# Two mixture layers of a 12-layer decoder: tokens sorted by expert and run as 128-slot tiles, in place of every expert on every token

**Profile.** One profiled execution on the slowest core, in us unless ns is written; L12 is line 12 of the kernel. 1 busy time (PEld: TensorE's weight loads), 2 busy tenths in 40 slices (PEclk: granted clock), 3 DMA queues, 4 the chain that ended last, 5 costly groups with the idle time before them and its releaser, 6 DMA issues.

```text
span 1732.9 us, 29604 instructions
## 1 busy us (share of the span) xinstructions
PE 1342.7 (77%) x11577; PEld 1107.5 (64%) x11577; DVE 1020.2 (59%) x2735; ACT 642.8 (37%) x1312; POOL 351.3 (20%) x481
## 2 busy tenths in 40 slices
PE   4546348797999886979898689899986979998552
PEld 2535226586977564969776468787764778876442
DVE  6685786646268556461876654439746553596711
ACT  2535345433513543344135442531544425215121
POOL 2020202201044022010530320016102200340213
PEclk8656568788999898989899879999988899999566
DMA  8000022000000200000020000000200000002043
GB/s 283 13 13 13 19 81 91 1 1 1 1 1 14 92 2 2 1 1 1 1 95 11 1 1 1 1 1 1 105 2 1 1 1 2 1 2 98 11 124 84
DMA packets 39145, 50.85 MB, mean 29 GB/s; under 512 B 14104, under 2 KB 34784, under 8 KB 37472
## 3 DMA queue, kind: packets, MB, share of 16 engines
q1 hardware_dynamic: 37984, 46.86, 8.2%
q0 software_dynamic: 1024, 2.10, 0.4%
HBM read 40.56 MB, written 8.39 MB: 28 GB/s over the span
## 4 chain that ended last, share of the span: by engine, by line
PE 64%; DVE 20%; ACT 7%; POOL 5%; issue 3%; DMA 1%; DVEq 0%; POOLq 0%; SPq 0%; ACTq 0%
PE psum L409 56%; PE psum L413 7%; DVE stats L1229 2%; POOL rstd L1978 2%; DVE soft L1615 2%; ACT mT L957 2%; DVE mx L1617 1%; ACT L947 1%; DVE mv L1233 1%; DVE xn L1239 1%; POOL sorted_dram L2091 1%; ACT soft L947 1%; POOL region_a L2094 1%; ACT t_b L973 1%; POOL soft L2024 1%
## 5 line engine op out<-in xcount | busy, mean ns | idle before, releaser
L1976 POOL TENSOR_TENSOR veps<-mv,eps 128x2 f32<-128x2 f32 (+1 forms) x92 | 19.0, 207 | 898.3 <-DVE mv L1233 898.1
L409 PE MATMUL psum<-xnT,wd 128*128 128x256 f32 x608 | 167.9, 429 | 4.6 <-DVE soft L1615 4.6
L947 ACT ACTIVATE soft<-soft 128x512 f32<-128x512 f32 (+1 forms) x146 | 88.7, 607 | 193.7 <-POOL soft L2024 171.6
L413 PE MATMUL psum<-consts,xn 128*128 128x128 f32 x160 | 46.1, 380 | 147.7 <-DVE xn L1239 147.6
L409 PEld LDWEIGHTS psum<-xnT,wd 128*128 128x128 f32 x608 | 124.6, 214 | 27.5 <-DVE soft L1615 7.8
L2024 POOL TENSOR_TENSOR soft<-soft,mx 128x512 f32<-128x512 f32 x96 | 100.1, 1043 | 198.1 <-DVE mx L1617 198.1
L951 ACT ACTIVATE region_c<-psum,vecs 128x256 f32<-128x256 f32 x256 | 108.0, 475 | 82.7 <-PE psum L409 81.2
L1634 DVE SCALAR_TENSOR_TENSOR xg<-psum,qT,xg 128x128 f32<-128x128 f32 x128 | 39.0, 347 | 163.4 <-PE psum L409 163.4
L413 PEld LDWEIGHTS psum<-consts,xn 128*128 128x128 f32 x160 | 25.6, 162 | 166.9 <-issue 155.4
L409 PE MATMUL psum<-xnT,region_b 128*128 128x256 f32 x512 | 129.4, 399 | 0.0
L413 PE MATMUL psum<-consts,soft 128*128 128x128 f32 (+1 forms) x568 | 93.8, 292 | 40.9 <-DVE soft L1434 15.3
(11 more groups left out here) (347 smaller groups left out, 2684.3 us busy)
## 6 DMA issues: line engine op xcount, KB each, us to landing
region_b<-e2a_dram SPq DMA_DIRECT2D x4, 2048.0 KB, 8.1
region_b<-e2b_dram SPq DMA_DIRECT2D x4, 2048.0 KB, 12.6
wd<-wd_dram SPq DMA_DIRECT2D x1, 4454.0 KB, 24.2
region_b<-e_dram SPq DMA_DIRECT2D x1, 4096.0 KB, 13.7
sorted_dram<-hpad SPq DMA_DIRECT2D x1, 3072.0 KB, 13.2
region_c<-sorted_dram SPq DMA_DIRECT2D x12, 256.0 KB, 3.7
y_sorted_dram<-region_a SPq DMA_DIRECT2D x12, 256.0 KB, 3.2
region_a<-e1v_dram SPq DMA_DIRECT2D x1, 2048.0 KB, 7.8
```

Source lines behind the costliest of these rows:

```text
L409: return nc.tensor.matmul(o, l, r, start=start, stop=stop)
L413: return nc.tensor.transpose(o, i, ident[0:n, 0:n])
L947: own.did(nc.scalar.activation(o, i, f, **k), sig_)
L1976: own.did(G.tensor_tensor(W.veps[:, :], W.mv[:, :, 1], eps_c[:, 0:W.T], ALU.add))
```

**Old kernel.**

- time, median of 3: 1732.23 us (1731.47 to 1739.39)
- the profiled execution: 1734.74 us, span 1732.9 us
- TensorE matmul busy: 1342.7 us, 77% of the span, 11577 instructions
- VectorE / ScalarE / GpSimd busy: 1020.2 / 642.8 / 351.3 us
- share of the chain that ended last: PE 64%, DVE 20%, ACT 7%, POOL 5%, DMA 1%
- moved by DMA: 50.85 MB, mean 29 GB/s
- mean granted TensorE clock: 0.846

**Reference program.**

```python
    def _moe(x, ln_w, ln_b, router_w, expert_wv, expert_proj):     # l1: E = 4, Dff = 512, one expert a token
        h = _layernorm(x, ln_w, ln_b)
        expert_idx = jnp.argmax(h @ router_w, axis=-1)
        out = jnp.zeros_like(x)
        for e in range(E):
            gate_raw, value = jnp.split(h @ expert_wv[e], 2, axis=-1)
            y = gate_raw * jax.nn.sigmoid(gate_raw) * value @ expert_proj[e]
            out = out + jnp.where((expert_idx == e)[..., None], y, 0.0)
        return out

    def _L2_ffn_ref(x, centroids, W1, b1, W2, b2):                # l2: E = 8, DFF = 512, two experts a token
        u = x.reshape(b * s, d)
        gates = jax.nn.sigmoid(u @ centroids.T)
        topk_vals, topk_idx = jax.lax.top_k(gates, TOP_K)
        mask = jnp.zeros_like(gates).at[jnp.arange(n)[:, None], topk_idx].set(topk_vals)
        gates = mask / jnp.sum(mask, axis=-1, keepdims=True)
        h = jax.nn.gelu(jnp.einsum('nd,edf->enf', u, W1) + b1[:, None, :], approximate=False)
        outs = jnp.einsum('enf,efd->end', h, W2) + b2[:, None, :]
        return jnp.einsum('ne,end->nd', gates, outs).reshape(b, s, d)

    x = x + _L1_ffn_ref(_layernorm(x), ...)     # attention, then _moe
    x = x + _L2_attn_ref(_layernorm(x), ...)
    x = x + _L2_xattn_ref(_layernorm(x), ctx, ...)
    x = x + _L2_ffn_ref(_layernorm(x), ...)
    x = x + _L3_attn_ref(_layernorm(x), ...)
```

**Modification.** The loop is split in three: l1 attention up to the l1 router for all four rounds (d1); l2 attention, cross-attention and the l2 gates for all four (d2); l3 attention and cross-attention (d3). Between them the mixtures run once over all 2048 tokens. `route` counts the tokens of each expert and gives every token a slot, with each expert's slots rounded up to whole tiles of 128; GpSimd scatters the normalised rows to DRAM with indirect DMAs (16 for l1, 32 for l2); SyncE reads the slots back, and for each tile, 19 for l1 and 39 for l2, it fetches the weights of the tile's expert (128 rows of 1536 or 1028 floats) into one of four buffers, at an address that it reads from a table. Each tile's result is stored to DRAM and the rows are gathered (16 or 32 indirect DMAs) before d2 or d3.

```diff
+SLOT_TILES1, SLOT_TILES2 = TILES + E1 - 1, 2 * TILES + E2 - 1
+EXP1, EXP2 = 2 * DFF1 + 4 * D, DFF2 + 4 * D + 4
+RING, AHEAD = 4, 2
...
+        exp_w = [region_a[:, EXP1 * i:EXP1 * (i + 1)] for i in range(RING)]
+        y_first, y_second = (region_a[:, 2048 * i:2048 * (i + 1)].rearrange("p (t d) -> p t d", t=TILES) for i in range(2))
...
+        slots_in = region_b[:, 0:SLOT_TILES2 * D].rearrange("p (t d) -> p t d", t=SLOT_TILES2)
+        slotsT = [region_b[:, 5120 + 128 * i:5248 + 128 * i] for i in range(RING)]
+        slot_y = [region_b[:, 5632 + 128 * i:5760 + 128 * i] for i in range(RING)]
+        gated = [region_b[:, 6144 + 512 * i:6656 + 512 * i] for i in range(AHEAD)]
+        hidden = [region_c[:, 512 * i:512 * i + 512] for i in range(AHEAD)]
...
                 yield
                 D_.wait_read(pe, g, (t, "xnT"))
                 token_rows(D_, g, (t, "router"), W.xnT, C["router"], E1)
-                wait_load(pe, "exp1", 0, 2)
-                def down(e, w):
-                    b = D_.claim(pe, g, (t, "down", e), "dve")
-                    for j in range(T2):
-                        for c in range(4):
-                            ins = mm(b[:, P * j:P * j + P], W.acts[:, e % 2, c, P * j:P * j + P], w[:, e, c, :],
-                                     c == 0, c == 3)
-                    D_.fill(g, (t, "down", e), ins)
-                for e in range(E1 + 1):
-                    if e < E1:
-                        for c in range(4):
-                            full(D_, g, (t, "gate", e, c), w1v_e[:, e, P * c:P * c + P], W.xnT, "act")
-                            full(D_, g, (t, "val", e, c), w1v_e[:, e, DFF1 + P * c:DFF1 + P * c + P], W.xnT, "dve")
-                    if e >= 1:
-                        D_.wait_read(pe, g, (t, "val", e - 1, 3))
-                        down(e - 1, w1p_e)
-                    yield
-                yield from single_head(D_, g, ("l2a", s), C["w2_qkv"], 4, XN, sig(("d_exp2", s), 1), W)
+                yield
+            def program_d2(g, s, W):
+                XN = stage("d2", "xn", s)
+                yield
+                yield from single_head(D_, g, ("l2a", s), C["w2_qkv"], 0, XN, sig(("d_exp2", s), 1), W)
...
-                wait_load(pe, "exp2", g, 2)
-                for e in range(E2 + 1):
-                    if e < E2:
-                        for c in range(4):
-                            full(D_, g, (t, "up", e, c), w2a_e[:, e, P * c:P * c + P], W.xnT, "act")
-                    if e >= 1:
-                        D_.wait_read(pe, g, (t, "up", e - 1, 3))
-                        down(e - 1, w2b_e)
...
+            def experts(name, tiles, ups):
+                def turned(k):
+                    b = R_.claim(pe, 0, (name, "xT", k), "act")
+                    i, g = slots_load(name, k)
+                    wait_load(pe, ("slots", i), g)
+                    R_.fill(0, (name, "xT", k), tr(b[:, 0:P], slots_in[:, k, :]))
+                def up(k):
+                    w = exp_w[k % RING]
+                    wait_load(pe, ("expert", k % RING), expert_load(name, k))
+                    R_.wait_read(pe, 0, (name, "xT", k))
+                    for i, (part, reader) in enumerate(ups):
+                        b = R_.claim(pe, 0, (name, part, k), reader)
+                        for c in range(4):
+                            o = DFF1 * i + P * c
+                            ins = mm(b[:, P * c:P * c + P], w[:, o:o + P], slotsT[k % RING])
+                        R_.fill(0, (name, part, k), ins)
+                def down(k):
+                    w = exp_w[k % RING]
+                    o = DFF1 * len(ups)
+                    R_.wait_read(pe, 0, (name, ups[-1][0], k))
+                    b = R_.claim(pe, 0, (name, "y", k), "dve")
+                    for c in range(4):
+                        ins = mm(b[:, 0:P], hidden[k % AHEAD][:, P * c:P * c + P], w[:, o + P * c:o + P * c + P], c == 0, c == 3)
+                    R_.fill(0, (name, "y", k), ins)
+                turned(0)
+                turned(1)
+                up(0)
+                for k in range(tiles):
+                    if k + 2 < tiles:
+                        turned(k + 2)
+                    if k + 1 < tiles:
+                        up(k + 1)
+                    down(k)
             for g in range(GROUPS):
-                take_turns(*(program_d(g, s, HALF[s]) for s in range(HALVES)))
+                take_turns(*(program_d1(g, s, HALF[s]) for s in range(HALVES)))
+            route("r1", E1, hot1[:, :, :].rearrange("p t e -> p (t e)"))
+            experts("m1", SLOT_TILES1, (("gate", "act"), ("val", "dve")))
+            for g in range(GROUPS):
+                take_turns(*(program_d2(g, s, HALF[s]) for s in range(HALVES)))
+            route("r2", E2, route_w[:, 5, :])
+            experts("m2", SLOT_TILES2, (("up", "act"),))
+            for g in range(GROUPS):
+                take_turns(*(program_d3(g, s, HALF[s]) for s in range(HALVES)))
...
+            def experts(own, name, tiles):
+                def turned(k):
+                    if name == "m1":
+                        evac(R_, own, 0, (name, "xT", k), slotsT[k % RING], P, scale=C["ln2w"], bias=C["ln2b"])
+                    else:
+                        evac(R_, own, 0, (name, "xT", k), slotsT[k % RING], P)
+                def up(k):
+                    if name == "m1":
+                        if k >= AHEAD:
+                            R_.wait_read(act, 0, (name, "val", k - AHEAD))
+                        evac(R_, own, 0, (name, "gate", k), gated[k % AHEAD], f=ACT.Silu)
+                        return
+                    if k >= AHEAD:
+                        R_.take(act, 0, (name, "y", k - AHEAD))
+                    b = R_.take(act, 0, (name, "up", k))
+                    for c in range(4):
+                        o = DFF2 + 4 * D + c
+                        ins = nc.scalar.activation(hidden[k % AHEAD][:, P * c:P * c + P], b[:, P * c:P * c + P], ACT.Gelu,
+                                                   bias=exp_w[k % RING][:, o:o + 1])
+                        if c < 3:
+                            own.did(ins)
+                    R_.done(own, 0, (name, "up", k), ins)
+                turned(0)
+                turned(1)
+                up(0)
+                for k in range(tiles):
+                    if k + 2 < tiles:
+                        turned(k + 2)
+                    if k + 1 < tiles:
+                        up(k + 1)
...
+            def experts(own, name, tiles):
+                def up(k):
+                    b = R_.take(dve, 0, (name, "val", k))
+                    R_.wait_read(dve, 0, (name, "gate", k))
+                    if k >= AHEAD:
+                        R_.take(dve, 0, (name, "y", k - AHEAD))
+                    R_.done(own, 0, (name, "val", k), V.tensor_tensor(hidden[k % AHEAD], gated[k % AHEAD], b, ALU.mult))
+                def down(k):
+                    b = R_.take(dve, 0, (name, "y", k))
+                    if k >= RING:
+                        wait_load(dve, ("slot_y", k % RING), slot_y_load(name, k - RING))
+                    R_.done(own, 0, (name, "y", k), V.tensor_copy(slot_y[k % RING], b[:, 0:P]))
+                if name == "m1":
+                    up(0)
+                for k in range(tiles):
+                    if name == "m1" and k + 1 < tiles:
+                        up(k + 1)
+                    down(k)
...
+            def scatter(name, slots):
+                pool.wait_ge(sig(name + "_slots", 0).sem, len(slots))
+                for slot in slots:
+                    row = rows_of(slot)
+                    for t in range(TILES):
+                        G.indirect_dma_start(sorted_dram, row[t], xn_keep[:, t, :], None).then_inc(scattered(), 16)
+            def gather(name, slots, tiles):
+                for k in range(tiles - RING, tiles):
+                    wait_load(pool, ("slot_y", k % RING), slot_y_load(name, k))
+                rows = [rows_of(slot) for slot in slots]
+                for t in range(TILES):
+                    for row, y in zip(rows, (y_first, y_second)):
+                        G.indirect_dma_start(y[:, t, :], None, y_dram[0:P * tiles, :], row[t]).then_inc(gathered(t // TPG), 16)
+            own = Own(pool, sig("pool_done", 0))
             for g in range(GROUPS):
-                own = Own(pool, sig("pool_done", 0))
-                take_turns(*(program_d(own, g, s, HALF[s]) for s in range(HALVES)))
+                take_turns(*(program_d(own, "d1", g, s, HALF[s]) for s in range(HALVES)))
+            wait_load(pool, "sorted_blank")
+            scatter("r1", [slot1])
+            gather("m1", [slot1], SLOT_TILES1)
+            for g in range(GROUPS):
+                take_turns(*(program_d(own, "d2", g, s, HALF[s]) for s in range(HALVES)))
+            scatter("r2", slot2)
+            gather("m2", slot2, SLOT_TILES2)
+            for e in range(2):
```

(249 more changed lines are left out.)

229 lines of the change are left out of this document (139 added, 90 removed), and 2 rows, old and new, of the table VECS.

**Estimate beforehand.** The prediction took the kernel to be bound by TensorE where the change acts, and the new tiles by serial weight fetches. Sum: 1732 - 436 + 495 + 123 + 45 + 30 = 1989 us; predicted 1985 us, range 1900 to 2075 us.

**Effect.** The edit cost 17.3% of the run time.

The changed kernel takes 2033.67 us (median of 4 runs, 2031.98 to 2037.52) where the one before took 1732.23 us: the ratio is 1.173, with a 95% interval of 1.170 to 1.177. The forecast was 1985 us, 1900 to 2075 us.

A forecast was written before the change was run, and what follows sets the result against it.

The forecast's parts named there:

- mixtures taken out of the rounds: The old l1 and l2 mixtures, about 47 and 62 us a round, all go: 436 us over four rounds.
- 19 l1 tiles: New l1 mixture: each tile pays a whole weight fetch in series; 160 to 213 us, taken as 190.
- 39 l2 tiles: New l2 mixture: each tile pays a whole weight fetch in series; 260 to 332 us, taken as 305.
- routing: count and table, scatters, slot loads, gathers: Routing between the loops is added in the open: 123 us of indirect DMA issues and about 45 us for the rest.
- l2 gates and slower second loop: The l2 gate arithmetic, hidden under expert matmuls before, comes out: some 30 us, a guess.
- The step that carried the forecast: Tile loops: SyncE's order blocks early fetches, so fetch, copy, issues and matmuls add up: 8.4 or 6.7 us at full clock.
- The clock: Tile loops: TensorE idles over half the time; a clock near 0.50 doubles matmuls, tiles up to 11.2 and 8.5 us.
- Table arithmetic, landings, slot loads and the last store: Routing apart from the indirect DMA issues: adds about 45 us.
- The step that was too small: The l2 gate arithmetic, no longer hidden under expert matmuls: some 30 us, a guess.
- the rival: Tile loops: fetches run ahead, TensorE bounds tiles at 123 us, kernel about 1620 us; faster by over 0.5%: chance 0.06.

**Why the prediction was right.**

**The main cause.** The kernel became 301 us slower because each of the 58 expert tiles fetches its weights in series with its own matmuls. SyncE issues the weights of a tile only after the store of the tile two before it, and that store waits for the result; so four weight buffers hold no fetch ahead. An l1 tile is a chain of 4.5 us fetch, 4.7 us matmuls, 0.3 us copy and about 0.7 us of issues and hand-overs, 10.2 us; an l2 tile takes 8.25 us. With nothing changed but the store's place in the loop, three tiles behind the fetch in place of one, the same bytes and the same matmuls took 1699.5 us in place of 2033.7. With the store two tiles behind it took 1756.2 us. With the old order and 50 of the 58 fetches left out altogether it took 1693.6 us, only 6 us below the kernel that runs them ahead, so it was the order and not the volume.

The terms of the forecast, in the profiled executions (the last but one is what the others leave; 4 us of it are two memsets of GpSimd behind the last gather):

| term | forecast, us | measured, us |
|---|---|---|
| mixtures taken out of the rounds | -436 | -438 |
| 19 l1 tiles | +190 | +194 |
| 39 l2 tiles | +305 | +325 |
| routing: count and table, scatters, slot loads, gathers | +168 | +156 |
| l2 gates and slower second loop | +30 | +55 |
| rest | 0 | +8 |
| sum | +257 | +300 |

The range held, but not each term: the tiles came out 24 us and the second loop 25 us above what was put down, routing 12 us below.

**What was removed.** The old mixtures were read as bound by TensorE and on the chain, 47 and 62 us a round. That held: TensorE was 97 to 100% busy in them, and all of it went.

**The tile.** The step that carried the forecast was to read the order of waits on SyncE from the code and to price one tile as a sum, fetch plus copy plus issues plus matmuls, not as a maximum. The fetches were put at 4.3 and 3.6 us, on the line through two transfers of the kernel before (655 KB in 4.0 us, 2048 KB in 8.1 us; 514 KB lies below both), and landed in 4.5 and 3.5 us. The copy and issues, put at 1.3 us, took 1.0. That line starts at 2.1 us for no bytes, so 58 serial fetches would cost some 120 us before their first byte is counted, an estimate from the two rows. The Trainium skill, "DMA: Bandwidth & Descriptors", section "Anatomy of one DMA — SWDGE (gpsimd) path", gives a fixed part of about 2 us besides the bytes for a DMA that GpSimd issues. The fetches here are issued by SyncE, for which that section gives no figure, and no run here splits a fetch in this way; the whole fetches measured 4.5 and 3.5 us. The same skill's first page, "Trainium Kernel Development and Optimization", lists double-buffering for performance under "Best Practices"; this kernel had four buffers and its fetches overlapped no matmuls, since the store that waits for a result was issued ahead of the next fetch.

**The clock.** It was forecast that TensorE would idle more than half of the time, that its clock would lie near half, and that a tile's matmuls would take up to twice as long; a value near the middle was taken, 10.0 us for an l1 tile and 7.8 for an l2 tile. It idled 53% in both loops, and the granted clock was 0.67 and 0.61, between the levels of 1.2 and 2.4 GHz. The matmuls took 4.7 us where 2.7 is full speed (l1), 3.8 where 1.8 to 2.0 is (l2), so somewhat more of the doubling came than was taken, above all in l2: most of the 24 us missing in the two tile terms. With useless matmuls in the waits the clock of the l2 tiles rose to 1.00 while that of the l1 tiles stayed at 0.60 to 0.65, and the kernel took 1964.5 us, 69 us less; so the clock is a second term. When the fetches ran ahead it rose to 0.91 and 1.00 by itself, so its low level came with the waits. The Trainium skill, "TensorE: Matmul & The Clock Gate", section "HAM oscillation — how this bites in real kernels", describes such a loop, in which the wait for each tile's DMA throttles the next tile's matmuls; the trace agrees, with 0.61 to 0.67.

**Routing.** 96 indirect DMAs at 1.29 us, with nothing running beside them, were put at 123 us. Measured: 1.26 us each for scatters and 1.25 for gathers, about 120 us, while TensorE, VectorE and ScalarE had next to nothing to do. With both scatters done twice the kernel took 62.6 us more, for 48 more indirect DMAs; the gathers were not tested in this way. Table arithmetic, landings, slot loads and the last store, put at 45 us, took about 35.

**The step that was too small.** The l2 gate arithmetic, hidden under the expert matmuls before, was a guess of 30 us. The second loop takes 146 us for four rounds where the same attention and cross-attention took 22.8 us a round before, 55 us more. The chain shows 9 us a round of small VectorE operations for the gates, 36 us. Of the other 19 us about 9 are no slowing: in three of the four rounds the chain also holds the copy of x and its statistics (941.38 to 946.00 us in the second round, where the first needs 905.24 to 906.77), work that before the change fell into the window counted to the old mixture. The last 10 us fit the clock, 0.65 in this loop where it was 0.83 before in that stretch, since the dense mixtures no longer stand between the thin layers. This last part is argued from rows, and no run isolates it.

**Why the rival did not come.** The faster outcome, near 1620 us with routing in it, asked for fetches that run ahead and a TensorE bound of 123 us for all tiles. When the order was mended, the loops took 175 us from first fetch to first gather and the kernel 1699.5 us: below the kernel before by 2%, and 80 us from 1620. Of these, 52 us lie in the tile loops, which must fill and drain and in which an l2 tile took 2.6 us where 1.8 was put down, waiting a little for its weights; some 25 us are the second loop. So even with its main fault taken away, sorting pays about 156 us for routing, 175 for the tiles and 55 in the second loop, 386 us in all, for the 438 us that it removes.

**What to carry to other kernels.**

A ring of buffers gives no prefetch by itself: walk the queue that issues the loads, and ask which wait stands ahead of the next load. If that wait is for a result of the tile before, the tile's time is the sum of load and compute, and how far back the store stands decides; here three tiles in place of one was worth 334 us. Work saved by sorting must be set against two indirect DMAs per 128 rows, one to scatter and one to gather (about 1.25 us each here), and against the stages that lose the dense work which used to cover them.

**What the runs showed of the hardware that was not expected.**

Matmuls that do no useful work can raise the average clock and miss their aim. With five of 384 columns in each l1 wait, the clock was 1.00 while they ran and 0.60 to 0.65 during the tile's own twelve matmuls, which stayed at 4.5 us (4.7 without them); with four in each l2 wait the tile's own matmuls ran at 1.00 and took 2.04 us in place of 3.80. The mean clock of the l1 loop, 0.88, hid this; only a window over the tile's own matmuls showed it.

With the stores three tiles behind, the 768 KB fetches took 4.6 us in the median, at 274 GB/s, where alone they took 4.5 us. The 514 KB fetches took 4.5 us in place of 3.5, at 223 GB/s, and the l2 tiles waited for some of them: 2.6 us a tile, where the matmuls alone need 1.9.
